# A two-layer decoder on one core: the row maxima of its attention scores as three bf16 parts, subtracted by one bf16 product per head, and the engines' orders planned anew

## The chip, the cores and the metric

The kernel runs on one core of a Trainium2 chip. A core has five engines with a queue of instructions each: TensorE (matrix products, PE in the profile, with its weight loads as PEld), VectorE (DVE), ScalarE (ACT), GpSimd (POOL) and SyncE (SP, which only issues DMAs here). The metric is the device time of the slowest core in microseconds, here of the only one. A measurement is the median of several runs.

## The reference

The input is a batch of 64 elements, each with 128 tokens of 128 features, and a context of 120 tokens for each. Two layers of three blocks each are applied, and after every block stands a residual sum and a layer norm. What matters here is the attention that occurs in four of the blocks, nine times per batch element:

```
# layer 0, cross attention: 16 heads of 8 features, 120 keys
score = jnp.einsum('bhqd,bhkd->bhqk', qh, kh) / np.sqrt(HEAD_DIM)
attn = jax.nn.softmax(score, axis=-1)
out = jnp.einsum('bhqk,bhkd->bhqd', attn, vh)
...
# layer 1: self attention, 16 heads, softmax first, causal zeros after it;
# cross attention, 8 heads of 16 features, 120 keys;
# a cell of six nodes, each an attention of 8 heads over 128 keys
```

A softmax subtracts the largest score of each row before the exponential. The other blocks are a state space mixer (a projection to 4352 channels with a causal convolution of four taps, 32 heads of state 64), a mixture of 8 experts with the best two weighted, a feed-forward layer and the norms.

## The kernel before

The 64 elements go through the core in trips of five (`SLOTS`), so 13 trips, the last with four. Each of the five slots holds one element at another place of the network: `SPLIT` says at which item of the list `chain()` a slot passes from the old element to the next one. So a trip consists of five elements' worth of work, partly of old and partly of new elements, and its instructions are the same in each steady trip (a loop over 11). Before it stands a trip that fills the slots, after it one without new elements for one slot, and a short one that drains the rest.

The order of the work on each engine is written out before the kernel is built. `schedule()` is a planner: `engine_times(kind, what)` gives for each item its parts as (engine, start after the part before, duration), `bank_use` how long the item's banks of PSUM are held, `URGENCY` what is added to an item's rank, and `CONV_AHEAD` how many convolutions may have their banks claimed at once. The planner takes the part that can start earliest, and of those the one with the longest path to the end plus urgency. Its result is one list of turns for each of PE, ACT, DVE and POOL, and the bank of each job out of a ring of seven (`RING`). SyncE's loads and stores in a trip are sorted by the planned ends. Within an engine everything is in order: an instruction that waits holds all that stand behind it.

One attention is a row of items. `qkv`: TensorE makes queries, keys and values, ScalarE (for the first attention partly VectorE) copies them out, the queries once for each head of a group with the other heads' features at zero. `scores` (TensorE): heads lie in four groups, one to a strip of 32 rows, so that four products run side by side; each group has a bank with 4 heads (16-head attentions) or 2 (8-head ones), queries as rows. VectorE takes the maximum of each row with one `tensor_reduce` per group (line 1637) into `top_score`. `turn_m` (TensorE, line 1035) transposes `top_score`, ScalarE copies the result to `top_T` (line 1266). `probs` (TensorE) makes the scores again, this time with keys as rows, and then subtracts the maxima in the same bank: for each head a product whose weights are a column of `neg_head` (-1 in one of the 32 rows of a strip) spread over all keys, and whose moving operand is `top_T` in f32. ScalarE takes the exponential (lines 1276 and 1278), `pv` multiplies by the values and a column of ones, and so on.

The transposed maxima lie in rows 0 to 3 (or 0 and 1) of each strip of 32; the other rows of `top_score` are zero from the start and are never written. TensorE's f32 products are two instructions each in the profile, bf16 ones are one. `upper(v)` reads the upper halves of f32 words as bf16, and the mixer's decay already uses it: its running sums are split into three parts by `split_sums` (lines 1570 to 1574) and multiplied in bf16 with columns of `neg_onehot_h`.

`turn_m` waits until the four maxima of its attention have been read out of their banks:

```
for j in range(a.groups):
    wait_read(pe, ("scores", n, s, j))
filled(pe.transpose(b[:, 0:P], top_score[:, s, :], ident), (kind, n, s))
```

`link(ins)` on an engine lets the engine wait for its own instruction, so that the next one can read what it wrote; `wait_read(eng, job)` waits until a job's bank has been read.

Of the kernel before, what the change touches and what calls it, by code (L numbers as in the profile page):

```python
# [18 lines left out]
BF16 = mybir.dt.bfloat16  # L19
# [92 lines left out]
SHAPE_COLS = 0  # L112
for _name, _n in (("ident", 128), ("tri", 128), ("onehot", 32), ("minus", 2), ("iota", 8), ("heads8", 2), ("heads16", 4), ("neg_head", 4), ("sum9", 9), ("fill", P)):
    SHAPE[_name] = (SHAPE_COLS, _n)
    SHAPE_COLS += _n
# [73 lines left out]
def engine_times(kind, what):  # L189
# [4 lines left out]
    if kind == "qkv":  # L194
        return {0: (("pe", 0, 0.65), ("dve", 0.88, 0.54), ("act", 0.6, 1.3)),
                1: (("pe", 0, 0.65), ("act", 0.88, 1.8))}.get(what.n, (("pe", 0, 0.65), ("act", 0.88, 1.2)))
    if kind == "scores":
        return {0: (("pe", 0, 1.7), ("dve", 2.09, 2.35)), 1: (("pe", 0, 0.8), ("dve", 1.16, 2.48))}.get(
            what.n, (("pe", 0, 0.42), ("dve", 0.71, 1.37)))
    if kind == "probs":  # L200
        return {0: (("pe", 0, 1.65), ("act", 2.05, 2.42)), 1: (("pe", 0, 1.65), ("act", 2.05, 2.06))}.get(
            what.n, (("pe", 0, 0.85), ("act", 1.17, 1.21)))
    if kind == "pv":
# [18 lines left out]
    if kind == "conv_silu":  # L222
# [16 lines left out]
        "experts_up": (("pe", 0, 1.75), ("act", 1.09, 1.8), ("pool", 1.9, 2.62), ("dve", 2.75, 1.12)),  # L239
        "experts_down": (("pe", 0, 4.0), ("dve", 1.2, 4.8), ("pool", 4.9, 0.86)),  # L240
        "own_out": (("pe", 0, 0.15), *residual),
# [35 lines left out]
def bank_use(kind, what):  # L277


    if kind == "scores":  # L280
        return [(0.0, 1, (j + 1) / 4) for j in range(4)]
    if kind == "probs":
# [15 lines left out]
PE_ITEM = 0.08  # L298
CONV_AHEAD = 2

URGENCY = dict(ssd_out=-40, causal_p=40, turn_x=40, conv=-20, lin1=-40, pv=5, conv_silu=-10, experts_down=-40)

# [149 lines left out]
class Body:  # L452
# [22 lines left out]
    def stats_count(self, s, name):  # L475

        return 1 + [STATS_IN[x[:2]] for x in self.sequences[s] if x[:2] in STATS_IN].index(name)

    def norm_count(self, s, name):

        return 1 + [what for kind, what, _ in self.sequences[s] if kind == "norm"].index(name)
# [11 lines left out]
def build_decoder(nc, d, out):  # L493
# [3 lines left out]
    with ctx:  # L497
        def sb(name, shape, dt=F32):
            return ctx.enter_context(nc.sbuf_tensor(name, shape, dt))
# [15 lines left out]
        causal_h = sb("causal_h", [P, P], BF16)  # L515
        onehot_h = sb("onehot_h", [P, M_HEADS], BF16)
        neg_onehot_h = sb("neg_onehot_h", [P, M_HEADS], BF16)
        edge_bias = sb("edge_bias", [P, 3 * NODES])
# [156 lines left out]
        silu_done = sem("silu_done")  # L675
        ssd_read = sem("ssd_read")
        keys_read = [sem(f"keys_read{s}") for s in slots]

# [153 lines left out]
        def _(pe):  # L832
# [25 lines left out]
            def emit(body):  # L858
# [102 lines left out]
                for kind, what, s, part in body.turns["pe"]:  # L961
# [69 lines left out]
                    elif kind == "turn_m":  # L1031
                        b = claim((kind, n, s))
                        for j in range(a.groups):
                            wait_read(pe, ("scores", n, s, j))
                        filled(pe.transpose(b[:, 0:P], top_score[:, s, :], ident), (kind, n, s))  # L1035
                    elif kind == "probs":
# [9 lines left out]
                        for m in range(a.per_group):  # L1046
                            for j, job in enumerate(jobs):
                                strip = slice(a.strip * j, a.strip * (j + 1))
                                ins = mm(to[j][0:a.keys, m * TOK:(m + 1) * TOK],
                                         const("neg_head")[strip, m:m + 1].to_broadcast([a.strip, a.keys]),  # L1050
                                         top_T(s)[strip], start=False, stop=(m == a.per_group - 1))
                                if m == a.per_group - 1:
                                    filled(ins, job)
# [366 lines left out]
        def _(dve):  # L1420
# [7 lines left out]
            dve.wait_ge(weights_in, WEIGHT_LOADS)  # L1428
            for h_, f_ in ((ident_h, ident), (causal_h, big[:, SLOTS - 1, 31, :]), (onehot_h, const("onehot"))):
                dve.tensor_copy(h_[:], f_)  # L1430
# [55 lines left out]
            def emit(body):  # L1486
# [10 lines left out]
                def take(ins, job):  # L1497

                    read_out(ins, job)
                    wait_read(dve, job)  # L1500

                def y_statistics(s):
# [96 lines left out]
                for kind, what, s, part in body.turns["dve"]:  # L1599
# [32 lines left out]
                    elif kind == "scores":  # L1632

                        for j in range(a.groups):
                            job = (kind, n, s, j)
                            b = arrived(dve, job)[:, 0:a.per_group * a.keys].rearrange("p (m t) -> p m t", m=a.per_group)
                            read_out(dve.tensor_reduce(tops(s, a, j), b, AX, ALU.max), job)  # L1637
                    elif kind == "turn_v":

# [91 lines left out]
def _host_layout(a):  # L1731
# [52 lines left out]
    for i in range(3):  # L1784
# [5 lines left out]
        minus=-(p[:, None] >= np.array([[32, 64]])).astype(f), onehot=(p[:, None] % M_HEADS) == np.arange(M_HEADS)[None, :], iota=np.broadcast_to(np.arange(8), (P, 8)),  # L1790
        heads8=sel(CROSS1.dh, CROSS1.per_group), heads16=sel(CROSS0.dh, CROSS0.per_group), neg_head=-((p[:, None] % 32) == np.arange(4)[None, :]).astype(f),
        sum9=np.broadcast_to(np.arange(9) == 8, (P, 9)), fill=parts)
# [36 lines left out]
```

## Time and profile before

| | |
|---|---|
| median of 3 runs | 6644.19 us (6643.26 to 6662.82) |
| the profiled execution | 6656.81 us, its span from the first to the last instruction 6654.7 us |
| instructions in the profile | 185893 |
| mean granted TensorE clock | 0.944 |
| TensorE busy | 5819.8 us, 87% |
| its weight loads | 4732.7 us, 71% |
| VectorE busy | 4637.8 us, 70% |
| ScalarE busy | 4371.0 us, 66% |
| GpSimd busy | 3383.4 us, 51% |
| moved from and to HBM | 26.55 and 4.19 MB, 5 GB/s |

A busy time is the union of an engine's instructions: matrix products overlap, so a busy TensorE need not be at its peak. The page cuts the span into 40 slices and gives the busy share of each in tenths. The views that group instructions give the busy time, the mean duration, and the idle time of the engine just before them with what ended it. The view of waits adds up, for each pair, how long an engine stood idle until another's instruction.

### The profile page before, as it was taken

The page shows a single profiled execution, that of the slowest core. Times are in us where ns is not written, and L with a number is a line of the kernel's source. Part 1 is how long each engine was busy: PE and PEld are TensorE (multiplying, and loading weights), DVE is VectorE, ACT ScalarE, POOL GpSimd, SP SyncE. Part 2 cuts the span into 40 slices and gives each one's busy share as a digit, 9 for nine tenths or more (in the row PEclk, how much of TensorE's full clock was granted, in tenths as well). Part 3 has the DMA queues.
Part 4 walks back from the last instruction along what each step waited for, and adds up shares of the span by engine and source line. Part 5 has one row for each costly group of instructions (what it writes and reads, how often), then busy time and mean ns, then how long its engine had stood idle before and what let it go on. Part 6 is the DMA issues. An engine that isn't in the chain of part 4 may idle for free. (4 is left out here: it accounts for less than half of the span.)

```text
span 6654.7 us, 185893 instructions
## 1 busy us (share of the span) xinstructions
PE 5819.8 (87%) x73187; PEld 4732.7 (71%) x73187; DVE 4637.8 (70%) x15516; ACT 4371.0 (66%) x12737; POOL 3383.4 (51%) x4553
## 2 busy tenths in 40 slices
PE   5888889888888889889888888898898898898887
PEld 4767777777677677677777777777777777777775
DVE  5856866866866866866866866876776776776753
ACT  4656756757756756766766766766766766766754
POOL 3643653654654553554554554564564564464541
PEclk8989999999999999999999999999999999999998
DMA  2000000000000000000000000000000000000000
GB/s 87 2 6 3 4 7 3 4 7 3 4 6 4 4 6 4 4 6 4 4 6 4 4 3 7 4 3 7 4 3 7 4 3 7 4 3 6 4 2 3
DMA packets 57260, 43.36 MB, mean 7 GB/s; under 512 B 30328, under 2 KB 55296, under 8 KB 55680
## 3 DMA queue, kind: packets, MB, share of 16 engines
q1 hardware_dynamic: 56320, 30.76, 1.6%
q8 instruction: 597, 9.78, 0.6%
q14 instruction: 343, 2.81, 0.1%
HBM read 26.55 MB, written 4.19 MB: 5 GB/s over the span
## 5 line engine op out<-in xcount | busy, mean ns | idle before, releaser
L834 PE MATMUL bank<-big 32*128 32x128 f32 (+7 forms) x20006 | 1524.8, 343 | 313.8 <-DVE top_score L1637 93.0
L1557 DVE SCALAR_TENSOR_TENSOR big<-bank,cols,big 128x127 f32<-128x127 f32 (+2 forms) x6144 | 1630.6, 343 | 132.4 <-ACT big L1189 131.2
L834 PEld LDWEIGHTS bank<-big 32*128 32x128 f32 (+3 forms) x20006 | 1003.7, 193 | 619.3 <-issue 285.8
L1388 POOL TENSOR_TENSOR tanh_v<-tanh_v,big 128x512 f32<-128x512 f32 x768 | 976.0, 1271 | 842.8 <-ACT tanh_v L1200 664.0
L1637 DVE TENSOR_REDUCE top_score<-bank 128x2 f32<-128x256 f32 (+3 forms) x2304 | 936.7, 470 | 474.6 <-PE bank L834 473.4
L1389 POOL TENSOR_TENSOR big<-tanh_v,big 128x512 f32<-128x512 f32 x768 | 978.4, 1274 | 60.2
L1189 ACT ACTIVATE big<-bank,cols 128x128 f32<-128x128 f32 x2048 | 767.0, 466 | 284.0 <-PE bank L834 282.8
L1278 ACT ACTIVATE big<-bank 128x256 f32<-128x256 f32 (+2 forms) x2048 | 676.5, 423 | 380.0 <-PE bank L834 379.9
L1347 POOL TENSOR_SCALAR rstd<-mv 128x1 f32<-128x1 f32 x640 | 145.3, 227 | 1456.0 <-DVE mv L1504 1320.1
L834 PE MATMUL bank<-x_in_T,in_w 128*128 128x128 f32 x4608 | 680.7, 293 | 47.2 <-DVE big L1557 14.6
L834 PE MATMUL bank<-big,shape_c 32*128 32x128 f32 (+2 forms) x13312 | 673.0, 284 | 15.2 <-ACT head_values L1261 11.9
L834 PEld LDWEIGHTS bank<-x_in_T,in_w 128*128 128x128 f32 x4608 | 605.2, 204 | 91.7 <-issue 20.6
L834 PEld LDWEIGHTS bank<-big,shape_c 32*128 32x128 f32 (+2 forms) x13312 | 616.2, 176 | 72.2 <-issue 35.7
L834 PE MATMUL bank<-big,cell_w 128*128 128x128 f32 x3072 | 525.3, 296 | 52.1 <-ACT big L1242 34.5
L834 PE MATMUL bank<-big,up_w 128*128 128x128 f32 x4096 | 508.2, 278 | 6.8 <-DVE top_score L1637 4.2
L834 PEld LDWEIGHTS bank<-big,cell_w 128*128 128x128 f32 x3072 | 426.0, 200 | 106.4 <-ACT big L1242 46.0
L834 PEld LDWEIGHTS bank<-big,up_w 128*128 128x128 f32 x4096 | 477.0, 192 | 25.5 <-DVE top_score L1637 9.5
L1585 DVE TENSOR_TENSOR ring_l<-bank,ring_l 128x512 f32<-128x512 f32 x512 | 329.7, 687 | 210.8 <-PE bank L834 208.2
L834 PE MATMUL bank<-big,head_values 128*17 128x128 f32 (+3 forms) x11264 | 440.5, 281 | 9.9 <-DVE top_score L1637 6.9
L1282 ACT ACTIVATE big<-bank 128x256 f32<-128x256 f32 (+1 forms) x576 | 249.1, 437 | 227.6 <-PE bank L834 225.0
L1349 POOL TENSOR_TENSOR rstd<-rstd,minus_half 128x1 f32<-128x1 f32 x640 | 361.2, 564 | 53.3
L1253 ACT ACTIVATE big<-bank,cell_bias,shape_c 128x128 f32<-128x128 f32 x768 | 313.9, 469 | 97.0 <-PE bank L834 96.9
(176 smaller groups left out, 10525.5 us busy)
## 6 DMA issues: line engine op xcount, KB each, us to landing
x_in_T<-in_x_T SPq DMA_DIRECT2D x64, 64.0 KB, 2.9
big<-in_prep SPq DMA_DIRECT2D x1, 4096.0 KB
x_N<-in_x SPq DMA_DIRECT2D x64, 64.0 KB, 1.8
out_x<-y SPq DMA_DIRECT2D x64, 64.0 KB, 1.6
ctx_T<-in_ctx_T SPq DMA_DIRECT2D x64, 60.0 KB, 1.8
in_w<-in_w_in SPq DMA_DIRECT2D x1, 2320.0 KB
up_w<-in_up SPq DMA_DIRECT2D x1, 2048.0 KB
misc_w<-in_misc SPq DMA_DIRECT2D x1, 1412.0 KB
```

Of the source, the lines that this page charges most:

```text
L834: return pe.matmul(o, lhsT, rhs, start=start, stop=stop, skip_group_check=True)
L1189: ins = act.activation(v[:, t, :], b[:, t * P:(t + 1) * P], ACT.Identity, scale=col("taps", TAPS * ch + TAPS - 1), bias=col("conv_b", ch))
L1253: ins = act.activation(queries_T(s, a)[:, m, :], b[:, 0:TOK], ACT.Identity, bias=bias, scale=const(f"heads{a.heads}")[:, m:m + 1])
L1278: ins = act.activation(to, sc, ACT.Exp, scale=what.scale)
L1282: read_out(act.activation(mixed_T(s, what), b[:, 0:what.rounds * TOK].rearrange("p (r t) -> p r t", r=what.rounds), ACT.Copy), (kind, what ...
L1347: link(pool.tensor_scalar(rstd[:, s, 0:1], mv[:, s, 1:2], 1e-6 if name == "node" else 1e-5, None, ALU.add))
L1349: pool.tensor_tensor(rstd[:, s, 1:2], rstd[:, s, 0:1], minus_half[:], ALU.pow).then_inc(rstd_ready[s], 1)
L1388: link(pool.tensor_tensor(th, th, u, ALU.mult))
L1389: pool.tensor_tensor(u, th, u, ALU.add).then_inc(silu_done, 1)
L1557: ins = dve.scalar_tensor_tensor(out=v[:, t, back:], in0=b[:, t * P:(t + 1) * P - back], scalar=col("taps", TAPS * ch + TAPS - 1 - back), ...
L1585: read_out(dve.tensor_tensor(m, b[:], m, ALU.mult), ("bc", t, s, odd))
L1637: read_out(dve.tensor_reduce(tops(s, a, j), b, AX, ALU.max), job)
```

## The change

Three things are changed.

First, VectorE splits the maxima. After the four reductions of an attention it waits for them, then writes into columns 8 and up of each strip the maximum less its upper half (a bf16 number), and after a further wait into columns 16 and up what is left of that less its own upper half. Both are one `scalar_tensor_tensor` over all four groups, 16 or 8 elements in each partition, on tiles in SBUF. The last one signals `tops_split`, and `turn_m` waits for that signal instead of the reductions. The transposed tile then has in each strip the maxima in rows 0 to 3, the first rest in rows 8 to 11, the second in rows 16 to 19.

Second, the product that subtracts a maximum is in bf16: its weights are a column of `neg_split_h`, which has -1 in the three rows of a head, and its moving operand is the upper halves of `top_T`. One instruction for each head stands where there were two. `neg_split_h` is made from the constant `neg_split` by one more cast at the start.

Third, the orders are planned anew from other numbers.

```
-        return {0: (("pe", 0, 0.65), ("dve", 0.88, 0.54), ("act", 0.6, 1.3)),
-                1: (("pe", 0, 0.65), ("act", 0.88, 1.8))}.get(what.n, (("pe", 0, 0.65), ("act", 0.88, 1.2)))
+        return {0: (("pe", 0, 0.65), ("dve", 0.88, 0.54), ("act", 0.65, 1.5)),
+                1: (("pe", 0, 0.65), ("act", 0.88, 1.46))}.get(what.n, (("pe", 0, 0.65), ("act", 0.88, 1.2)))
     if kind == "scores":
-        return {0: (("pe", 0, 1.7), ("dve", 2.09, 2.35)), 1: (("pe", 0, 0.8), ("dve", 1.16, 2.48))}.get(
-            what.n, (("pe", 0, 0.42), ("dve", 0.71, 1.37)))
+        return {0: (("pe", 0, 1.7), ("dve", 2.09, 2.85)), 1: (("pe", 0, 0.8), ("dve", 1.16, 2.98))}.get(
+            what.n, (("pe", 0, 0.42), ("dve", 0.71, 1.85)))
     if kind == "probs":
-        return {0: (("pe", 0, 1.65), ("act", 2.05, 2.42)), 1: (("pe", 0, 1.65), ("act", 2.05, 2.06))}.get(
-            what.n, (("pe", 0, 0.85), ("act", 1.17, 1.21)))
+        return {0: (("pe", 0, 1.05), ("act", 1.4, 2.42)), 1: (("pe", 0, 1.05), ("act", 1.4, 2.06))}.get(
+            what.n, (("pe", 0, 0.55), ("act", 0.85, 1.21)))
...
-        "experts_down": (("pe", 0, 4.0), ("dve", 1.2, 4.8), ("pool", 4.9, 0.86)),
+        "experts_down": (("pe", 0, 4.0), ("dve", 1.9, 4.0), ("pool", 4.1, 0.86)),
...
     if kind == "scores":
-        return [(0.0, 1, (j + 1) / 4) for j in range(4)]
+        return [(0.0, 1, (j + 1) / 4 * (0.82 if what.heads == 16 else 0.74)) for j in range(4)]
...
-CONV_AHEAD = 2
-
-URGENCY = dict(ssd_out=-40, causal_p=40, turn_x=40, conv=-20, lin1=-40, pv=5, conv_silu=-10, experts_down=-40)
+CONV_AHEAD = 3
+
+URGENCY = dict(ssd_out=-40, causal_p=40, turn_x=40, conv=-20, lin1=-40, pv=5, conv_silu=-40, scores=10, turn_o=20, cum=-10, norm=5)
...
+    def tops_count(self, s, a):
+
+        return 1 + [what for kind, what, _ in self.sequences[s] if kind == "scores"].index(a)
...
+        tops_split = [sem(f"tops_split{s}") for s in slots]
...
                         b = claim((kind, n, s))
-                        for j in range(a.groups):
-                            wait_read(pe, ("scores", n, s, j))
+                        if with_me("scores", a, s):
+                            pe.wait_ge(tops_split[s], body.tops_count(s, a))
                         filled(pe.transpose(b[:, 0:P], top_score[:, s, :], ident), (kind, n, s))
...
                                 ins = mm(to[j][0:a.keys, m * TOK:(m + 1) * TOK],
-                                         const("neg_head")[strip, m:m + 1].to_broadcast([a.strip, a.keys]),
-                                         top_T(s)[strip], start=False, stop=(m == a.per_group - 1))
+                                         neg_split_h[strip, m:m + 1].to_broadcast([a.strip, a.keys]),
+                                         upper(top_T(s))[strip], start=False, stop=(m == a.per_group - 1))
...
+                def subtract_upper(s, a, to, of):
+
+                    words = top_score[:, s, :].rearrange("p (j c) -> p j c", j=a.groups)
+                    halves = top_score[:, s, :].bitcast(BF16).rearrange("p (j c h) -> p j c h", j=a.groups, h=2)
+                    return dve.scalar_tensor_tensor(out=words[:, :, to:to + a.per_group],
+                                                    in0=halves[:, :, of:of + a.per_group, 1], scalar=-1.0,
+                                                    in1=words[:, :, of:of + a.per_group], op0=ALU.mult, op1=ALU.add)
...
                             read_out(dve.tensor_reduce(tops(s, a, j), b, AX, ALU.max), job)
+                        for job in [(kind, n, s, j) for j in range(a.groups)]:
+                            wait_read(dve, job)
+                        link(subtract_upper(s, a, 8, 0))
+                        subtract_upper(s, a, 16, 8).then_inc(tops_split[s], 1)
```

## Rows read from the trace of the kernel before

**Rows 1.** The page: busy time by engine, and three lines of the 40 slices.
```profile
PE 5819.8 (87%) x73187; PEld 4732.7 (71%) x73187; DVE 4637.8 (70%) x15516; ACT 4371.0 (66%) x12737; POOL 3383.4 (51%) x4553
...
PE   5888889888888889889888888898898898898887
...
DVE  5856866866866866866866866876776776776753
...
PEclk8989999999999999999999999999999999999998
```

**Rows 2.** Waits of the span: who waited for whom, us, times, longest.
```profile
DVE top_score L1637 <- PE bank L834: 473.4, 246, 6.4
...
ACT big L1189 <- PE bank L834: 282.8, 245, 66.7
...
DVE big L1557 <- ACT big L1189: 131.2, 119, 7.0
...
PE bank L834 <- DVE top_score L1637: 116.2, 130, 2.9
PEld bank L834 <- DVE top_score L1637: 97.6, 151, 2.8
...
PE bank L1035 <- DVE top_score L1637: 27.4, 54, 1.6
```

**Rows 3.** Stretches of one trip: PE, PEld, DVE, ACT, POOL busy (instructions), PEclk, DMA.
```profile
2982.00:3073.00 91.00, 77.77 (x950) 64.41 (x951) 66.99 (x234) 58.81 (x181) 53.96 (x70) 0.91 0.02 5
3073.00:3173.00 100.00, 94.93 (x1306) 78.83 (x1305) 51.37 (x165) 67.90 (x215) 27.39 (x49) 1.00 0.02 4
3173.00:3413.00 240.00, 209.81 (x2466) 169.09 (x2462) 203.02 (x687) 169.95 (x473) 149.24 (x177) 0.93 0.01 3
3413.00:3490.50 77.50, 68.10 (x974) 54.83 (x966) 37.64 (x118) 41.35 (x119) 30.55 (x54) 0.93 0.04 9
```

**Rows 4.** The same stretches, the reductions of line 1637 alone: DVE busy (instructions).
```profile
2982.00:3073.00 91.00, 12.96 (x35) 0.91 0.02 5
3073.00:3173.00 100.00, 18.56 (x51) 1.00 0.02 4
3173.00:3413.00 240.00, 30.18 (x72) 0.93 0.01 3
3413.00:3490.50 77.50, 8.96 (x20) 0.93 0.04 9
```

**Rows 5.** Groups of PE by line and shape: xcount, busy us, mean ns, idle before.
```profile
L834 PE MATMUL bank<-big,shape_c 32*128 32x128 f32 x8192 | 437.2, 281 | 0.0
...
L834 PE MATMUL bank<-cum,neg_onehot_h 96*128 96x128 bf16 x2048 | 200.3, 219 | 0.0
...
L834 PE MATMUL bank<-big,shape_c 32*120 32x128 f32 x3072 | 157.2, 282 | 0.4 <-ACT big L1266 0.4
```

**Rows 6.** Timeline of PE: start us, us from first start to last end, what.
```profile
3217.45 0.62 PE L834 MATMUL bank<-big,shape_c 32*128 32x128 f32 x16
...
3229.17 0.39 PE L834 MATMUL bank<-cum,neg_onehot_h 96*128 96x128 bf16 x4
```

**Rows 7.** Groups of DVE by line and shape.
```profile
L1597 DVE TENSOR_TENSOR big<-big,z_silu 128x256 f32<-128x256 f32 x64 | 46.4, 725 | 2.2
...
L1574 DVE SCALAR_TENSOR_TENSOR cum<-cum_rest,shape_c 96x128 f32<-96x128 bf16 x64 | 25.6, 400 | 2.2
```

**Rows 8.** Single lines of DVE: duration ns min/median/max, first and last start.
```profile
L1597 DVE TENSOR_TENSOR big<-big,z_silu x64: 424/542/1201, 141.4 to 6385.4; 128x256 f32<-128x256 f32 x64
...
L1521 DVE SCALAR_TENSOR_TENSOR y<-big,rstd,x_N x64: 319/346/1347, 475.0 to 6649.9; 128x128 f32<-128x128 f32 x64
...
L1574 DVE SCALAR_TENSOR_TENSOR cum<-cum_rest,shape_c x64: 346/348/1232, 95.6 to 6320.5; 96x128 f32<-96x128 bf16 x64
```

**Rows 9.** Timeline of POOL and DVE near 3265 us.
```profile
3265.33 1.26 POOL L1388 TENSOR_TENSOR tanh_v<-tanh_v,big 128x512 f32<-128x512 f32 x1
3265.39 1.34 DVE L1521 SCALAR_TENSOR_TENSOR y<-big,rstd,x_N 128x128 f32<-128x128 f32 x1 [0.38 <-POOL rstd L1349]
```

More of the change, by code:

```diff
@@ L112 @@
 SHAPE_COLS = 0
-for _name, _n in (("ident", 128), ("tri", 128), ("onehot", 32), ("minus", 2), ("iota", 8), ("heads8", 2), ("heads16", 4), ("neg_head", 4), ("sum9", 9), ("fill", P)):
+for _name, _n in (("ident", 128), ("tri", 128), ("onehot", 32), ("minus", 2), ("iota", 8), ("heads8", 2), ("heads16", 4), ("neg_split", 4), ("sum9", 9), ("fill", P)):
     SHAPE[_name] = (SHAPE_COLS, _n)
@@ L516, in build_decoder @@
         onehot_h = sb("onehot_h", [P, M_HEADS], BF16)
+        neg_split_h = sb("neg_split_h", [P, 4], BF16)
         neg_onehot_h = sb("neg_onehot_h", [P, M_HEADS], BF16)
@@ L1428, in _ @@
             dve.wait_ge(weights_in, WEIGHT_LOADS)
-            for h_, f_ in ((ident_h, ident), (causal_h, big[:, SLOTS - 1, 31, :]), (onehot_h, const("onehot"))):
+            for h_, f_ in ((ident_h, ident), (causal_h, big[:, SLOTS - 1, 31, :]), (onehot_h, const("onehot")),
+                           (neg_split_h, const("neg_split"))):
                 dve.tensor_copy(h_[:], f_)
@@ L1790, in _host_layout @@
         minus=-(p[:, None] >= np.array([[32, 64]])).astype(f), onehot=(p[:, None] % M_HEADS) == np.arange(M_HEADS)[None, :], iota=np.broadcast_to(np.arange(8), (P, 8)),
-        heads8=sel(CROSS1.dh, CROSS1.per_group), heads16=sel(CROSS0.dh, CROSS0.per_group), neg_head=-((p[:, None] % 32) == np.arange(4)[None, :]).astype(f),
+        heads8=sel(CROSS1.dh, CROSS1.per_group), heads16=sel(CROSS0.dh, CROSS0.per_group), neg_split=-((p[:, None] % 8 == np.arange(4)[None, :]) & (p[:, None] % 32 < 24)).astype(f),
         sum9=np.broadcast_to(np.arange(9) == 8, (P, 9)), fill=parts)
```

## The prediction

> **What bounds the kernel now.** I read the page first. TensorE is busy 5819.8 us of 6654.7 (87%), VectorE 70%, ScalarE 66%, and the slices repeat from about the fourth on: one trip of five batch elements after another, with TensorE at 8 or 9 tenths throughout and VectorE swinging between 6 and 8 [rows 1]. The chain of waits on the page covers only the very end of the span, so the question "which wait ends last" has to come from the waits. There the largest ones of VectorE and ScalarE end with TensorE: VectorE's row maxima wait 473.4 us for score products, ScalarE's conv heads 282.8 us for theirs [rows 2]. The other way round TensorE waits for the row maxima 116.2 us and its weight loads 97.6 us, mostly for banks that the maxima still hold; for the turn of the maxima itself only 27.4 us [rows 2]. TensorE mostly leads, but not everywhere: I cut one trip (2982 to 3490.5 us, 508.5 us) into four stretches [rows 3]. In the second TensorE is busy 94.93 of 100 us and VectorE 51.37. In the third, 240 us long, where the convolutions of the new elements run, VectorE is busy 203.02 us (85%), GpSimd 149.24 us (62%), TensorE 209.81 us (87%) at a granted clock of 0.93, a mix of its 1.2 and 2.4 GHz levels. There no engine leads alone. The first (VectorE 74%) lies between, the fourth is like the second with less work.
>
> Attentions are spread over all four. Four maxima instructions make one attention; the stretches hold 35, 51, 72 and 20 of them [rows 4], so about 9, 13, 18 and 5 attentions, 45 a trip, and 9 x 64 = 576 in the run, that is 12.8 trips' worth.
>
> **The head products (TensorE).** Today the maximum of each head is subtracted by an f32 product with 32 weight rows, which the profile shows as two instructions: 8192 + 3072 = 11264 [rows 5] for 576 attentions, that is 5632 products of two. Four of them (four row strips) run side by side. Sixteen take 0.62 us and one lasts 0.28, so the last starts 0.34 us after the first: three steps between four waves, 0.11 us a wave [rows 5, 6]. Four heads thus cost two waves, 0.22 us. After the change they are one wave of bf16 products. No row shows bf16 in strips. The nearest is the bf16 product of 128 columns in the decay stage: four in 0.39 us, one lasting 0.219, so 0.057 us from start to start, its own weight load included [rows 5, 6]. If strips stream side by side as the f32 ones do, a wave costs 0.057 us; if a wave is no faster than an f32 one, 0.11; if nothing overlaps, 4 x 0.057 = 0.228, no gain at all. I take 0.057, because the f32 wave of 0.11 is the same streaming twice as long and its four loads already fit inside. That frees 0.163 us for four heads: 0.65 us in the two attentions of 16 heads, 0.33 in the seven of 8, (2 x 0.65 + 7 x 0.33)/9 = 0.40 us on average; with the other two values 0.27 or nothing.
>
> The Trainium skill, TensorE: Matmul & The Clock Gate, LDWEIGHTS, has a load take as long as its columns, 128 of them 107 ns however few rows, so four loads in a row would need about 0.43 us (an estimate from that page) and a wave would be dearer than today's 0.22 us. The trace disagrees as far as it goes: the full-row bf16 products with a load each are 0.057 us apart [rows 6].
>
> **The split (VectorE).** Each attention gets two scalar_tensor_tensor of 16 or 8 elements per partition, both inputs in SBUF, each behind a wait: first for the four maxima to be written, then for the first difference. Price from the rows: 128 elements 319 ns at least, 256 elements 424 [rows 8], so 0.82 ns an element, and 16 elements about 0.23 us. A linked instruction sits 2.2 us / 64 = 34 ns idle before it [rows 7]. Together 2 x (0.23 + 0.03) = 0.52 us. To that comes something that the minimum hides: instructions of this kind, with two inputs from SBUF, stand while GpSimd runs a long one. The scalar_tensor_tensor issued at 3265.39 us, 0.06 us after a GpSimd product of 1.26 us began, took 1.34 us instead of 0.32 and ended right behind it [rows 8, 9]. On average this cost the gating product 725 - 424 = 301 ns and the cumulative-sum split 400 - 346, 0.05 us [rows 7, 8]. Per attention 0.1 to 0.6 us; I take 0.2 for each of the two, the middle: 0.92 us an attention (0.62 to 1.12), 0.92 x 576 = 530 us more VectorE work, 70% to 78% of the span. Behind the two waits stand conv taps, maxima of other slots and normalisations; who waits for these is ScalarE's tanh and TensorE's next projection.
>
> **The turn of the maxima (TensorE)** now waits for the second difference, not for the maxima. Behind it in program order stand the other slots' products. It is issued 0.5 us later in the plan, which counts the split at 0.48 to 0.5 us; what the split takes beyond that, 0.4 us by the above, TensorE may stand.
>
> **The orders.** All four compute queues and SP's loads and stores are ordered anew, from new costs (the split, shorter head products, other costs for projections and expert sums), new priorities, and with three instead of two convolutions in flight. Conv taps wait 131.2 us for ScalarE's heads [rows 2], 10.2 us a trip; a third conv in flight can take at most that. The price on the other side is banks: it holds one more of seven while the scores want four, and TensorE's waits for the maxima's banks, 116.2 + 97.6 = 214 us or 16.7 a trip, could double. For the priorities no row gives a price; TensorE's idle time, 508.5 - 450.6 = 57.9 us a trip (from the four stretches' sums), is the most that any order can win. I take -5 us a trip for all of it, half of the taps' wait.
>
> **The sum, per trip of 508.5 us.** First, second and fourth stretch: 27 attentions x 0.40 us, times TensorE's share there (240.8 of 268.5 us, 0.90): -9.7. Third stretch: 18 x 0.40 at half, since no engine leads: -3.6; VectorE there 18 x 0.92 at half: +8.3. First stretch, 9 x 0.92 at a quarter: +2.1. In the second and fourth VectorE has half its time free and hides the split. Orders: -5. Together -7.9 us, x 12.8 = -101 us. The start gains one small cast, under 0.32 us [rows 8]. The profiled execution took 6656.8 us (span 6654.7 and 2.1 around it), so 6656 becomes 6556; the median of the runs lies 12.6 us lower, and the forecast is **6543 us**, 1.5% faster.
>
> **Rivals.**
> *VectorE takes over (slower).* GpSimd is busy 62% of the third stretch [rows 3]; a split that meets a long product of GpSimd loses its remainder, and the second difference can meet the next one. If that makes VectorE the engine that leads in those 240 us, the whole 18 x 0.92 = 16.6 us is on the path, the head products there gain nothing, and the new orders, planned with 0.5 us, gain nothing: -9.7 + 16.6 + 2.1 = +9.0 us a trip, +115: 6759 us. It decides from 7.6 of the 16.6 us on the path there, where the sum is nought. For it: VectorE at 85%, and rows 8 and 9. Against it: VectorE still idles 37 us there and a later turn can be covered by other slots' products.
> The Trainium skill, SBUF — State Buffer, Who interferes with whom, states it as an exclusive lock: a VectorE instruction with two SBUF inputs and a GpSimd instruction that reads SBUF block each other whole. Rows 9 agree.
> *Head products no cheaper than an f32 wave (even).* With 0.27 us freed: -6.5 - 2.4 + 8.3 + 2.1 = +1.5, and orders at -2 instead of -5: about 0, 6644 us. The f32 strips' four loads per 0.11 us would be the limit. This is also the case of the change not doing what it says.
> *All hidden (much faster).* If the new order covers the split everywhere, 45 x 0.40 x 0.9 = 16.1 and 10.2 us of taps are won: -26.3 a trip, -337: 6307 us. VectorE's 30% of free time allows it; the third stretch speaks against.
> The clock cuts both ways: a TensorE with less to do in the third stretch may be granted 0.93 less often; 0.03 lower is 6 us a trip, within the range.
>
> **Numbers.** The forecast 0.48, much faster 0.12, even 0.15, slower 0.25. A difference under 0.3% (20 us) can't be told from none here: faster 0.6, same 0.15, slower 0.25. The forecast's own range is 6480 to 6620; with a part of the outer cases the range is 6390 to 6740.
>
> **What would show it.** TensorE instructions fall by 5632; bf16 head products in waves of about 0.06 us; VectorE gains 1152 instructions, minimum near 0.23 us, mean near 0.43 with maxima over 1.2; waits of the turn of the maxima above 27 us but below 150. Wrong if those waits grow past 250 us, if bf16 waves take 0.2 us, or if a trip's third stretch lengthens while the others shorten.

## The result

The changed kernel takes 6769.41 us (median, 6762.23 to 6778.55), the kernel before 6650.56 us in the same series: a ratio of 1.0178, 95% interval [1.0155, 1.0200]. The forecast was 6543 us and its range ended at 6740, so both direction and range were wrong. The page of the changed kernel, whose profiled execution has a span of 6776.7 us, against [rows 1]:

```profile
PE 5760.4 (85%) x67555; PEld 4534.2 (67%) x67555; DVE 4963.3 (73%) x16669; ACT 4407.5 (65%) x12737; POOL 3393.0 (50%) x4553
...
PE   4988888888888888888888888888888888888887
PEclk7979899899899899899899999899999899898898
...
L1513 DVE SCALAR_TENSOR_TENSOR top_score<-top_score 128x8 f32<-128x8 bf16 (+1 forms) x1152 | 375.8, 326 | 106.2 <-DVE top_score L1652 8.0
```

TensorE lost its 5632 instructions and is busy 59 us less, VectorE has 1153 more (1152 of the split and one cast) and is busy 326 us more, and the granted clock shows more eights: its mean fell from 0.944 to 0.912. The split (line 1513 now) is 375.8 us in all, 326 ns each. The waits, against [rows 2] (line 1637 is now 1652, 834 is 840, 1035 is 1041, 1557 is 1572, 1189 is 1195):

```profile
DVE top_score L1652 <- PE bank L840: 380.4, 255, 6.4
...
PE bank L1041 <- DVE top_score L1513: 124.8, 121, 3.0
...
PEld bank L840 <- DVE top_score L1652: 58.7, 130, 1.1
PE bank L840 <- DVE top_score L1652: 41.6, 92, 1.4
DVE big L1572 <- ACT big L1195: 41.1, 43, 7.2
```

Every wait that the prediction worried about is shorter, or in its bounds: the banks of the maxima 100 instead of 214 us, the conv taps 41 instead of 131, the turn of the maxima 125 (27 to 150 forecast). The kernel is slower all the same. The sum of its waits doesn't tell why; one place in the trace shows a part of it. The timeline of VectorE, GpSimd and TensorE (start, duration, engine, line):

```profile
3248.30 2.50 DVE L1513 SCALAR_TENSOR_TENSOR top_score<-top_score 128x16 f32<-128x16 bf16 x2
3250.72 0.19 DVE L1662 RECIPROCAL inv<-bank 128x8 f32<-128x8 f32 x1
...
3248.29 1.26 POOL L1395 TENSOR_TENSOR big<-tanh_v,big 128x512 f32<-128x512 f32 x1
3249.51 1.26 POOL L1394 TENSOR_TENSOR tanh_v<-tanh_v,big 128x512 f32<-128x512 f32 x1
...
3250.95 0.30 PE L1041 MATMUL bank<-shape_c,top_score 128*128 128x128 f32 x1 [2.92 <-DVE top_score L1513]
```

Both halves of one split, two instructions whose shortest takes 0.167 us, need 2.50 us: the first ends with one GpSimd product, the second with the next. VectorE's queue stands with them, and TensorE starts its turn of the maxima after 2.92 us idle.

### The profile page after: what moved, and what is told of

It reads as the page before. It is cut to its first block and busy times, and to the rows that moved or that the text cites. A ratio compares the mean times of both kernels' runs of the same rounds, so it can differ in the third digit from the quotient of the medians.

```text
span 6776.7 us, 177367 instructions
## 1 busy us (share of the span) xinstructions
PE 5760.4 (85%) x67555; PEld 4534.2 (67%) x67555; DVE 4963.3 (73%) x16669; ACT 4407.5 (65%) x12737; POOL 3393.0 (50%) x4553
## 5 line engine op out<-in xcount | busy, mean ns | idle before, releaser
L840 PE MATMUL bank<-big 32*128 32x128 f32 (+5 forms) x20006 | 1537.5, 354 | 243.9 <-DVEq L1454 43.8
L840 PE MATMUL bank<-x_in_T,in_w 128*128 128x128 f32 x4608 | 721.0, 305 | 64.0 <-DVE big L1572 25.3
L840 PEld LDWEIGHTS bank<-x_in_T,in_w 128*128 128x128 f32 x4608 | 639.3, 214 | 108.9 <-DVE big L1572 29.4
L840 PE MATMUL bank<-big,cell_w 128*128 128x128 f32 x3072 | 549.3, 304 | 116.4 <-issue 46.2
L840 PE MATMUL bank<-big,up_w 128*128 128x128 f32 x4096 | 537.3, 287 | 17.2 <-DVE big L1690 6.6
L840 PE MATMUL bank<-big,head_values 128*17 128x128 f32 (+3 forms) x11264 | 467.0, 288 | 24.8 <-ACT big L1284 13.7
L1513 DVE SCALAR_TENSOR_TENSOR top_score<-top_score 128x8 f32<-128x8 bf16 (+1 forms) x1152 | 375.8, 326 | 106.2 <-DVE top_score L1652 8.0
L1206 ACT ACTIVATE tanh_v<-big 128x512 f32<-128x512 f32 x512 | 324.7, 642 | 132.7 <-POOL big L1395 93.3
L1236 ACT ACTIVATE ring_l<-bank 128x512 f32<-128x512 f32 x512 | 301.2, 604 | 153.7 <-PE bank L840 139.1
L1662 DVE RECIPROCAL inv<-bank 128x8 f32<-128x8 f32 (+1 forms) x576 | 121.8, 212 | 368.9 <-PE bank L1082 365.2
```

The lines of the kernel that those rows point to most:

```text
L840: return pe.matmul(o, lhsT, rhs, start=start, stop=stop, skip_group_check=True)
L1206: act.activation(tanh_v[:, i % 2, 0:n * P].rearrange("p (t c) -> p t c", t=n), v, ACT.Tanh).then_inc(tanh_done, 1)
L1236: read_out(act.activation(ring_l[:, 2 * (u % 2) + odd, :], b[:], ACT.Exp), job)
L1513: return dve.scalar_tensor_tensor(out=words[:, :, to:to + a.per_group], in0=halves[:, :, of:of + a.per_group, 1], scalar=-1.0, in1=words[: ...
```

## The experiments

Theories: **A**, the split costs what was lost (VectorE's own time, its stands behind GpSimd, the later turn); **B**, TensorE has less to stream, its granted clock falls, and the gain of bf16 goes back; **C**, the new orders are themselves worse. All ratios are to the kernel before on the same chip, three rounds each; where one number is put in us, it is a difference of ratios times 6650 us, good to about 20 us. The time at the low one of the clock's two levels follows from the mean granted clock c: 2 x (1 - c) x span, 745 us before (0.944) and 1193 after (0.912). "Old orders" are the planner numbers of before.

### One part of the change at a time

The kernel `orders_only` has the new planner numbers, but f32 products and no split; `split_bf16_old_orders` has the split and bf16 products in the old orders.

```diff
-                        if with_me("scores", a, s):
-                            pe.wait_ge(tops_split[s], body.tops_count(s, a))
+                        for j in range(a.groups):
+                            wait_read(pe, ("scores", n, s, j))
...
-                                         neg_split_h[strip, m:m + 1].to_broadcast([a.strip, a.keys]),
-                                         upper(top_T(s))[strip], start=False, stop=(m == a.per_group - 1))
+                                         const("neg_split")[strip, m:m + 1].to_broadcast([a.strip, a.keys]),
+                                         top_T(s)[strip], start=False, stop=(m == a.per_group - 1))
...
-                        for job in [(kind, n, s, j) for j in range(a.groups)]:
-                            wait_read(dve, job)
-                        link(subtract_upper(s, a, 8, 0))
-                        subtract_upper(s, a, 16, 8).then_inc(tops_split[s], 1)
```

> The new planner numbers and orders alone: maxima not split, head products in f32 as before, so the computation of the kernel before. Theory A (the split is what costs: VectorE's two instructions and the later turn of the maxima): about the time before, ratio 0.995 to 1.010, since the plan leaves 0.5 us per attention for a split that is not there and too little for the f32 products; the clock stays near 0.944. Theory B (TensorE, with less to stream, is granted its full clock less of the time): ratio 0.995 to 1.005 and clock near 0.944, as its products are all there. Theory C (the new orders themselves are worse): ratio 1.015 or more, with the wait before the conv taps down but other waits up.

Measured 1.0142 [1.0122, 1.0162], clock 0.932: slower than A or B allow, just under what C named.

> The split and the bf16 head products under the planner numbers of before. Theory A: ratio 1.02 or more, since now the plan doesn't know of the split; TensorE's waits for the second difference at the turn above 150 us. Theory B: ratio 1.01 to 1.02 with a clock of 0.92 or less. Theory C: faster than before, ratio 0.98 to 0.99.

Measured 1.0176 [1.0158, 1.0194], clock 0.919: under A's bound of 1.02 though the turn's wait is 172 us as A had it, inside B's bounds, and against C. The orders are worse by themselves, yet with split and bf16 they make no difference (1.0176 old, 1.0178 new). Split and bf16 were then taken apart in the old orders. `bf16_only` has the bf16 products without the split, so only the upper half of each maximum is subtracted (what is taken from a whole row leaves a softmax's quotient as it is); `split_only` has the split and its wait, and f32 products.

> The head products in bf16, without a split, orders of before: the product takes the upper half of each maximum alone, so that a row is shifted by its maximum cut to bf16, which the softmax's division takes out again. VectorE does what it did before. Theory A: TensorE's freed 0.40 us an attention is won with nothing against it, ratio 0.970 to 0.985. Theory B: TensorE's clock falls to 0.93 or lower and takes it back, ratio 0.99 to 1.01. Theory C: 0.970 to 0.985 like A.

Measured **0.9824** [0.9807, 0.9840], 6530.8 us, clock 0.932, faster than both kernels.

> The split with the turn waiting for it, the head products in f32 of the whole maxima, orders of before. Theory A: 576 x 0.6 to 0.9 us more on VectorE and the turn later, ratio 1.02 to 1.04, clock as before or slightly lower. Theory B: TensorE has all its products, ratio 1.00 to 1.01, clock 0.94. Theory C: 1.00 to 1.01.

Measured 1.0284 [1.0267, 1.0301], clock 0.938. Both lie where A put them. So bf16 gives 117 us and the split costs 189 us with f32 products, 234 with bf16 ones: there is a gain, smaller than the 170 us of the forecast, and the split takes twice as much.

Where? The same stretches in both kernels, in the old orders, each cut at the starts of the same maxima (the 965th, 1000th, 1049th, 1121st and 1141st, nearest to the cuts of [rows 3]; columns as there). Without the split:

```profile
2921.10:3010.70 89.60, 75.97 (x852) 61.14 (x849) 67.13 (x234) 58.13 (x180) 53.65 (x69) 0.87 0.02 5
3010.70:3108.70 98.00, 90.40 (x1192) 72.52 (x1191) 52.98 (x170) 68.73 (x217) 29.08 (x51) 1.00 0.02 4
3108.70:3355.60 246.90, 218.13 (x2549) 171.87 (x2550) 208.71 (x699) 178.11 (x490) 150.80 (x184) 0.94 0.01 3
3355.60:3414.50 58.90, 50.00 (x637) 40.58 (x637) 31.06 (x101) 32.10 (x99) 27.41 (x46) 0.91 0.06 12
```

With it:

```profile
3026.10:3114.50 88.40, 73.77 (x849) 59.20 (x850) 72.57 (x251) 58.75 (x180) 53.67 (x69) 0.92 0.02 5
3114.50:3214.80 100.30, 90.60 (x1192) 72.03 (x1190) 59.01 (x196) 69.09 (x217) 29.06 (x51) 1.00 0.02 4
3214.80:3471.70 256.90, 220.40 (x2549) 171.47 (x2549) 218.86 (x735) 178.12 (x490) 150.74 (x184) 0.93 0.01 3
3471.70:3533.50 61.80, 50.87 (x640) 41.06 (x637) 35.68 (x111) 32.48 (x99) 27.48 (x47) 0.92 0.05 11
```

In the third stretch VectorE has 36 more instructions and 10.15 us more work, and the stretch is 10.0 us longer, as much as VectorE's busy time grew. The second and the fourth grow by 2.3 and 2.9 us, though VectorE idles almost half of them. The first is 1.2 us shorter in this trip, at a clock of 0.92 instead of 0.87; in the mean of nine trips, cut in the same way, the four grew by 2.5, 3.3, 10.3 and 2.9 us.

### Which part of the split: the wait, the work, or GpSimd

`split_not_awaited` is `bf16_only` with the split's two instructions written into a spare tile, and no turn waits for them. `one_input_awaited` has the wait of the changed kernel, and in place of the two instructions a reduction with one input from SBUF over the same elements, which only copies them; the head products subtract the upper half alone.

```diff
-                    return dve.scalar_tensor_tensor(out=words[:, :, to:to + a.per_group],
-                                                    in0=halves[:, :, of:of + a.per_group, 1], scalar=-1.0,
-                                                    in1=words[:, :, of:of + a.per_group], op0=ALU.mult, op1=ALU.add)
+                    return dve.tensor_reduce(words[:, :, to:to + a.per_group],
+                                             words[:, :, of:of + a.per_group].unsqueeze(3), AX, ALU.max)
```

> As bf16_only (0.982), and VectorE makes the split's two instructions with their two waits into a spare tile that nobody reads; the turn of the maxima waits for the maxima alone. The split awaited cost 238 us (6531 to 6768). If it is the later turn that costs: most of the 238 us stay away, ratio 0.982 to 0.992. If it is VectorE's added work with its stalls behind GpSimd: most are there, ratio 1.005 to 1.018.

Measured 1.0129 [1.0104, 1.0155]: with nobody waiting the split still costs 203 us. The later turn is the remaining 31, hardly more than the uncertainty.

> As split_bf16_old_orders (1.018), with each of the two scalar_tensor_tensor replaced by a tensor_reduce of one element each, with one input from SBUF, the same waits and the turn waiting for the second; the columns that it writes meet weights of zero and the product takes the upper halves alone. If the standing behind GpSimd's instructions costs (182 us of it in the changed kernel's VectorE rows): ratio 0.995 to 1.008 and no duration above 0.3 us. If the work and the wait themselves cost: ratio 1.010 to 1.018.

Measured 0.9946 [0.9929, 0.9962]: 153 us of the split's 234 are gone, although as many instructions stand in the same place and the turn waits for them. The two instructions in the view by line (count, then shortest/median/longest ns, first and last start in us), first the copy:

```profile
L1512 DVE TENSOR_REDUCE top_score<-top_score x1152: 161/163/172, 157.3 to 6593.7; 128x8 f32<-128x8 f32 x164, 128x16 f32<-128x16 f32 x28
```

and the split of `split_bf16_old_orders`, with its group of the page:

```profile
L1513 DVE SCALAR_TENSOR_TENSOR top_score<-top_score x1152: 167/170/1234, 157.3 to 6757.2; 128x8 f32<-128x8 bf16 x164, 128x16 f32<-128x16 bf16 x28
...
L1513 DVE SCALAR_TENSOR_TENSOR top_score<-top_score 128x8 f32<-128x8 bf16 (+1 forms) x1152 | 384.5, 334 | 99.0 <-DVE top_score L1652 0.2
```

At the median both take nearly the same; the copy never takes more than 172 ns, the split up to 1234. In this trace 276 of the 1152 took over 250 ns, each of them beside a GpSimd product, and each ended within 0.2 us of one's end. The mean of 334 lies 164 above the median: 164 x 1152 = 189 us of standing; 153 us came out at the end when the second input went. The Trainium skill, SBUF — State Buffer, Who interferes with whom, says that a VectorE instruction with at most one SBUF input, outside the 2-port modes, does not contend with GpSimd, and that one with two contends with a GpSimd instruction that reads SBUF. These two lines agree.

The third stretch with the copy, to be set against the two above:

```profile
3155.30:3404.20 248.90, 216.46 (x2549) 170.11 (x2550) 210.37 (x736) 178.08 (x490) 150.71 (x184) 0.95 0.01 3
```

It is 2.0 us longer than without the two instructions, the split's 10.0. So the small instructions are mostly hidden even where VectorE is 85% busy; what counts there is their standing. The lengths of the four stretches in the old orders, cut as above, in the mean of nine trips (us):

| | first | second | third | fourth |
|---|---|---|---|---|
| f32 products (`before`) | 87.5 | 101.8 | 252.2 | 60.8 |
| f32 and split (`split_only`) | 91.1 | 103.6 | 257.9 | 62.8 |
| bf16 (`bf16_only`) | 88.2 | 98.0 | 247.2 | 58.6 |
| bf16, copy (`one_input_awaited`) | 90.1 | 99.2 | 248.8 | 59.5 |
| bf16, split not awaited (`split_not_awaited`) | 90.9 | 101.8 | 257.1 | 61.2 |
| bf16 and split (`split_bf16_old_orders`) | 90.7 | 101.4 | 257.5 | 61.5 |

With the split the third stretch takes 257 to 258 us, be the products f32 or bf16, the turn awaited or not; without it bf16 shortens it by 5.0 us. So there VectorE with the split sets the length, and not the products. This is also where most of the 45 us between 234 and 189 lie: the split lengthens the third stretch by 5.7 us a trip with f32 products and by 10.3 with bf16 ones, all four together by 13.0 and 19.1.

### The changed kernel itself

`bf16_new_orders` is `bf16_only` with the new planner numbers, `after_one_input` the changed kernel with the one-input copy instead of the split.

> As bf16_only with the planner numbers of the changed kernel, which count a split that is not there. If the new orders are worse by themselves as with f32 (1.014): ratio 0.993 to 1.000. If they were only worse there because they count the f32 products too short: ratio 0.970 to 0.982, better than with the old orders.

Measured 0.9959 [0.9942, 0.9976], clock 0.910.

> The changed kernel, new orders and all, with the split's two instructions replaced by a reduction with one input from SBUF of the same size, which copies the values, so nothing is split, and the head product subtracts the upper half alone. In the old orders this was worth 158 us of the split's 238 (0.9946 against 1.0176). If standing behind GpSimd costs as much in the changed kernel, 0.990 to 1.000. If the new orders, planned with the split, hide most of it, 1.008 to 1.018.

Measured 1.0082 [1.0058, 1.0105], clock 0.900: between the two. In the new orders the steps from before to after are therefore: bf16 -117 us (0.9824), new orders +90 (0.9959), the two instructions without a second input and their wait +82 (1.0082), the second input +64 (1.0178), in all +119. In the old orders: -117, 0, +81, +153, in all +117. So in the new orders the second input costs 90 us less, and just as much is lost elsewhere. The standing itself is hardly less: the mean is 326 ns instead of 334, 181 us above the median instead of 189.

### Does the clock take the gain back?

`bf16_twice` issues each bf16 head product of `bf16_only` twice, with weights of -0.5.

> The kernel with only the bf16 head products (ratio 0.9824, low clock for 891 us of its run against 745 before) with each of these products issued twice with weights of -0.5, so that the same amount is subtracted. TensorE issues as many instructions as before the change, half of the columns of the f32 version stay saved or none, depending on how f32 streams. If the gain came from the streaming time of the head products, half to all of it is lost again: 0.990 to 1.000, at a granted clock of .932 or higher. If a busier TensorE holds its clock and so gives the time back, the clock rises to .94 or more and the ratio stays at 0.980 to 0.986.

Measured 0.9817 [0.9801, 0.9834]. The page and the view of the clock:

```profile
PE 5695.5 (87%) x73187; PEld 4563.5 (70%) x73187; DVE 4631.5 (71%) x15517; ACT 4369.0 (67%) x12737; POOL 3385.4 (52%) x4553
...
core 0: 6541.2 us, clock 0.942
```

As many instructions as before the change, a clock as before (759 us low; `bf16_only` has 888), and no time lost. That is what B forecasts, but a TensorE off the path would lose nothing either. The stretches of the same trip tell the two apart:

```profile
2930.60:3017.30 86.70, 73.26 (x937) 58.56 (x938) 66.91 (x235) 58.06 (x180) 53.61 (x69) 0.92 0.02 5
3017.30:3116.70 99.40, 91.93 (x1304) 74.49 (x1302) 52.94 (x171) 68.73 (x217) 29.11 (x51) 1.00 0.02 4
3116.70:3364.90 248.20, 220.01 (x2733) 175.10 (x2734) 207.81 (x700) 178.17 (x490) 150.65 (x184) 0.94 0.01 3
3364.90:3424.70 59.80, 50.96 (x693) 41.61 (x694) 30.91 (x101) 32.22 (x100) 27.52 (x47) 0.91 0.05 11
```

Where `bf16_only` had the same clock (1.00, 0.94 and 0.91 in the last three), the stretch with doubled products is 1.4, 1.3 and 0.9 us longer; in the first the clock is 0.92 instead of 0.87, and the stretch 2.9 us shorter. In the mean of nine trips the four change by -1.2, +1.4, -0.2 and +1.2 us. So B is borne out in part: where the clock doesn't rise the doubled products cost time, and the lower clock of the first stretch takes back some of bf16's gain.

If the clock were also why the split is dearer with bf16 (234 to 189), doubling should help there too. `split_bf16_twice`:

> The split and the bf16 products in the old orders (1.0176), each head product issued twice with half the weight. TensorE has 5632 more instructions to run and nothing less. Alone the split cost 189 us with f32 products and 238 with bf16 ones, and the low clock grew by 103 us with f32 and by 214 with bf16 (745 to 848, 891 to 1105). If that difference is the clock, doubled products, which alone took the low clock from 891 back to 758 us at no cost (0.9817), do so here too: 1.008 to 1.015, clock near .93, low for 850 to 1000 us. If the split's stalls cost more because TensorE has less slack, or the added products are on the path, 1.017 to 1.027.

Measured 1.0205 [1.0185, 1.0225], clock 0.927. The low clock shrank (1097 to 992 us), and the time didn't: it grew by 19 us, as much as the uncertainty. A busier TensorE holds its clock, but the 45 us between 234 and 189 aren't won back by it.

### Which planner number

```diff
-CONV_AHEAD = 2
+CONV_AHEAD = 3
```

> The kernel before with one number of the planner changed, three convolutions in flight instead of two, and the orders planned from that. The prediction gave this edit half of the taps' wait, 5 us a trip, and named the banks as its price. If that holds, the wait of the conv taps for ScalarE falls from 131 us to about 60 and the ratio is 0.990 to 0.998. If the third convolution takes banks that the scores want, the waits of TensorE for the maxima's banks grow past 116 + 98 us and the ratio is 1.003 to 1.015. If a new plan merely lands somewhere, as costs and priorities have done so far, anything within 0.99 and 1.015 with no such wait behind it.

Measured 1.0646 [1.0628, 1.0663], outside of all three expectations. The waits:

```profile
PE bank L840 <- DVE top_score L1652: 101.4, 135, 3.0
...
DVE big L1572 <- ACT big L1195: 86.7, 74, 7.0
...
PEld bank L840 <- DVE top_score L1652: 74.6, 164, 1.6
```

The taps wait less and the maxima's banks cost less than before, too, and still 430 us are lost. Neither the gain nor the price that the prediction named is what happened.

> The kernel before with the new priorities alone, costs and the number of convolutions in flight as before. The new orders as a whole cost 1.4% (ratio 1.0142 without split and bf16). If the priorities are what is worse in them, 1.008 to 1.016. If it is the costs or the third convolution, 0.997 to 1.004.

Measured 0.9979 [0.9969, 0.9989].

> The kernel before with the new costs of the planner alone (the split's 0.5 us, shorter head products, projections, expert sums, the hold of banks), two convolutions in flight and the old priorities. New priorities alone gave 0.9979, the third convolution alone 1.0646, all of it together 1.0142. If the third convolution is the harm, 0.99 to 1.004; if the costs are, 1.01 or more.

Measured 1.0422 [1.0404, 1.0440]. Third convolution +6.5%, costs +4.2%, priorities -0.2%, all together +1.4%: the three don't add up, and two of them are far worse alone than all together. In the changed kernel the third convolution even helps; `after_ahead_2` goes back to two:

> The changed kernel with two convolutions in flight instead of three, orders planned from that with all other new numbers kept. The third convolution alone cost 6.5% in the kernel before. If it is what makes the new orders no better than the old ones, 0.99 to 1.008. If the other new numbers go with a third convolution and the plan is as good either way, 1.012 to 1.022; worse than that if they need it.

Measured 1.0273 [1.0249, 1.0297]. Nor do truer numbers make a better plan. `bf16_probs_planned` is `bf16_only` with the planner's time for `probs` shortened to what the products now take, and nothing else:

> As bf16_only with one planner number changed: the costs of the second score product and the head products as the changed kernel has them (1.05 and 0.55 us on TensorE instead of 1.65 and 0.85). If orders that know the true cost are better: ratio 0.970 to 0.980. If a new plan is as likely worse as better: 0.980 to 0.995.

Measured 1.0135 [1.0118, 1.0152], outside of both expectations, 3.2% slower than with the old times, which are too long for bf16. Last, `bf16_only` with the new priorities:

> The bf16 head products of the upper half alone with the old costs and the new priorities. The priorities alone took 0.2% and the bf16 products 1.8%. If they add up, 0.978 to 0.983. If another plan is as likely worse under bf16 products as the new costs and the whole new plan were, 0.984 to 1.0, with a clock below .932.

Measured **0.9778** [0.9762, 0.9794], 6511.7 us: the fastest of all, 3.9% below the changed kernel.

## Why the prediction was wrong

**The head products: size of the step right, its share too high.** A wave was to cost 0.057 us, and eight products of an 8-head attention 0.33 us less. The timeline of the changed kernel:

```profile
3117.58 0.29 PE L840 MATMUL bank<-big,neg_split_h 32*128 32x128 bf16 x8
```

The f32 ones took 0.62 [rows 6], so 0.33 less, as forecast. But of 0.40 x 576 = 230 us freed, the sum let 170 reach the end; 117 did. By place, in the nine trips of the table: the second, third and fourth stretch got 3.8, 5.0 and 2.2 us shorter, about as forecast (4.7, 3.6 and 1.8), the first 0.7 us longer instead of 3.2 shorter. There TensorE's time at the low clock rose from 9.5 to 20.1 us, and the doubled products point at it as the cause. The prediction named the clock, but in the third stretch, and set it at 6 us a trip.

**The split: the failed step.** The sum had 0.92 us an attention, 530 us of VectorE work, and let 133 reach the end. The work is less: the shortest takes 0.167 us, not 0.23, the mean is 0.33, not 0.43, and VectorE is busy 4988.9 - 4645.6 = 343 us more between `bf16_only` and `split_bf16_old_orders`, 0.60 us an attention. But 234 of these 343 us come out, 68% instead of 25%. What failed is the overlap. "In the second and fourth VectorE has half its time free and hides the split" put at nothing what measured 3.3 and 2.9 us in the mean of nine trips; the third grew by 10.3 instead of 8.3, the first by 2.5 instead of 2.1. VectorE's free time was read as room, the 37 us in the third stretch too. The copies, which don't stand, use this room: the third stretch grows by 1.7 us for 5.9 us of them. The split's stands aren't hidden there: in a queue kept in order, an instruction that stands delays whatever follows it.

**The stand behind GpSimd** was seen in [rows 8, 9], and its size was put nearly right (0.2 us for each; measured 0.16). What was missed is that this is the main part of the split's cost in the old orders, 153 of 234 us.

**The orders: wrong sign.** -5 us a trip, -64 in all, was half of a wait. The wait went as forecast and further (131 to 41 us) and brought nothing. The orders alone are 94 us slower with f32 and 90 with bf16; only against the split do they earn it back. How the loss is shared therefore depends on the order of the steps: in the old orders the split costs 234 us and the orders nothing, in the new ones the split costs 82 + 64 = 146, near its 133, and the orders 90. Either way the two together cost 236 us, where the sum had 133 - 64 = 69; the other 53 us of the miss are the products'.

**The signs that were named** mostly passed: instructions, waves, longest split, turn waits below 150. The test "wrong if the third stretch lengthens while the others shorten" looked at the right place, but in the old orders all but the first lengthened in the trip shown. The turn's wait, on which two of the signs hung, costs about 31 us in the old orders.

**The slower rival** gave 6759 us, 10 from the result, by VectorE leading in the third stretch. That much of it is shown in the old orders: with the split the stretch takes 257 to 258 us whatever the products are, and they gain nothing there. Its number is luck. In the old orders its bill holds in sum: -9.7 us a trip for the products (117 / 12.8 = 9.1 measured), 16.6 + 2.1 = 18.7 for the split (234 / 12.8 = 18.3), orders at nought. By place it doesn't: the split lengthened the third stretch by 10.3, not 16.6 us, and 8.7 lie in the three others, which the rival had at 2.1. Its 0.92 us an attention were 0.60, and in the changed kernel the split costs 146 us and the orders 90, where it had 239 and nothing.

**Open**: why the split lengthens the three other stretches, where VectorE has time free; why new orders that shorten the waits lose 90 us; and where the 430 us of the third convolution go.

## To carry to other kernels

Before two small instructions go to an engine that is 85% busy in a stretch, compare that stretch at the same instructions with and without them, and the other stretches too; shares of the span hide what they cost. An instruction with two SBUF inputs beside a busy GpSimd is priced by its mean with stands, not by its shortest, and the same place with one input, or no instruction at all (here the rest of the maximum needn't be subtracted), may be worth more than the whole edit. Test an edit first in the old orders: planning anew moved this kernel by -0.2 to +6.5%, by +3.2% with a truer number, and hides what the edit does.

## What was not expected of the hardware

An instruction of 8 or of 16 elements takes 0.16 to 0.18 us where it doesn't stand; the line drawn from 128 and 256 elements gave 0.23 for 16. And the granted clock can fall behind a short lull of TensorE, in the middle of a kernel that keeps it 85% busy. Four stretches of the changed kernel (columns as in [rows 3]):

```profile
3012.49:3020.49 8.00, 7.07 (x98) 3.82 (x94) 3.70 (x16) 5.05 (x13) 1.30 (x4) 1.00 0.01 2
3020.49:3024.49 4.00, 1.96 (x11) 1.24 (x10) 1.86 (x7) 1.45 (x5) 1.98 (x5) 1.00 0.00 0
3024.49:3034.73 10.24, 5.23 (x23) 4.94 (x24) 1.35 (x7) 2.87 (x12) 0.36 (x3) 0.50 0.24 46
3034.73:3044.73 10.00, 8.69 (x117) 7.84 (x116) 7.55 (x19) 6.81 (x23) 8.09 (x14) 1.00 0.07 19
```

TensorE is busy 7.07 of 8 us at 2.4 GHz, then 1.96 of 4, and the next 10.24 us run at 1.2 GHz. In the kernels with old orders the low time went from 745 us (f32) to 888 (bf16) and 1097 (bf16 and split); with the copy, which doesn't stand, it is 885 (0.933), so there the stands go with a lower clock of TensorE. It is no rule: in the new orders the kernel with the copy has the lowest clock of all, 0.900 against 0.912 with the split. What the clock adds to the cost of the split these runs don't settle.
